# The sums of w2's magnitudes: all 32 tiles on VectorE instead of the even ones alone

**Profile.** The page is one execution under the profiler, slowest core; times in us unless marked ns, Lnnn a source line. Parts: engine busy times, 40 slices in busy tenths (PEclk is TensorE's granted clock), DMA queues, the critical chain, the costliest instruction groups (busy, mean ns, idle before and its releaser), DMA issues.

```text
span 2120.7 us, 31582 instructions; the slowest of 8 cores (2109.0 to 2120.7 us)
## 1 busy us (share of the span) xinstructions
PE 1994.7 (94%) x9388; PEld 934.4 (44%) x9388; DVE 1521.9 (72%) x2458; ACT 884.9 (42%) x1137; POOL 451.6 (21%) x792
## 2 busy tenths in 40 slices
PE   4668987599999999999999999999999999999997
PEld 3445532244444444444444444444444444444443
DVE  6824896477777878687777879687777778785616
ACT  6776612324435252525344352515243342525241
POOL 1110175512113131302122121303021121312101
PEclk9889998899999999999999999999999999999999
DMA  8859543445455362736354563726353644624331
GB/s 248 251 145 247 173 112 137 132 94 184 90 199 120 122 192 85 209 93 197 78 199 100 170 148 100 211 88 200 98 184 85 208 100 152 162 90 159 95 120 40
DMA packets 254839, 308.35 MB, mean 145 GB/s; under 512 B 135080, under 2 KB 194638, under 8 KB 254416
## 3 DMA queue, kind: packets, MB, share of 16 engines
q1 hardware_dynamic: 254672, 306.33, 49.3%
HBM read 232.88 MB, written 41.94 MB: 130 GB/s over the span
## 4 chain that ended last, share of the span: by engine, by line
PE 87%; DVE 5%; issue 3%; ACT 2%; POOL 1%; DMA 1%; SPq 1%; DVEq 0%; POOLq 0%; ACTq 0%
PE pb L698 41%; PE pc L760 24%; PE pt L760 10%; PE pc L667 5%; PE pb L647 4%; PE pt L613 2%; DVE raw L1153 1%; DVE raw L1155 1%; ACT xs L888 1%; DVE xs L1259 1%; POOL wst L528 1%; DMA wst<-w 1%; DVE pool L1251 0%; ACT gel L894 0%; DMA xl<-x 0%
## 5 line engine op out<-in xcount | busy, mean ns | idle before, releaser
L975 ACT ACTIVATE gel<-pb,b1col,a1col 128x512 f16<-128x512 f32 x512 | 396.6, 775 | 496.6 <-PE pb L698 496.2
L473 POOL TENSOR_SCALAR te<-mv 128x1 f32<-128x1 f32 x256 | 130.3, 509 | 1570.5 <-DVE mv L1330 910.2
L698 PE MATMUL pb<-n2fm,w1r 128*128 128x512 bf16 x1856 | 424.5, 387 | 40.5 <-ACT gel L975 32.6
L760 PE MATMUL pc<-w2r,gel 128*128 128x512 fp8e4 x1440 | 325.5, 379 | 0.0
L698 PEld LDWEIGHTS pb<-n2fm,w1r 128*128 128x128 fp8e4 x1856 | 184.4, 100 | 264.4 <-issue 58.7
L698 PE MATMUL pb<-n2fm,wst 128*128 128x512 bf16 x1344 | 292.4, 379 | 0.0
L968 ACT COPY pool<-pc 128x512 f32<-128x512 f32 x90 | 52.7, 585 | 411.0 <-PE pc L760 411.0
L760 PEld LDWEIGHTS pc<-w2r,gel 128*128 128x128 f16 x1440 | 140.9, 98 | 169.9
L929 ACT ACTIVATE pool<-pool,rsn 128x1024 f32<-128x1024 f32 x127 | 156.6, 1233 | 139.1 <-POOL rsn L478 139.1
L698 PE MATMUL pb<-n2fm,w2r 128*128 128x512 bf16 x896 | 202.0, 379 | 0.0
L698 PEld LDWEIGHTS pb<-n2fm,wst 128*128 128x128 fp8e4 x1344 | 131.5, 98 | 158.5
(11 more groups left out here) (148 smaller groups left out, 2426.4 us busy)
## 6 DMA issues: line engine op xcount, KB each, us to landing
xs<-x SPq DMA_DIRECT2D x64, 512.0 KB, 9.1
out<-xs SPq DMA_DIRECT2D x63, 512.0 KB, 3.9
xl<-x SPq DMA_DIRECT2D x60, 512.0 KB, 5.2
w1r<-scr_w SPq DMA_DIRECT2D x58, 512.0 KB, 6.2
wst<-scr_cw SPq DMA_DIRECT2D x45, 512.0 KB, 9.2
w1r<-scr_cw SPq DMA_DIRECT2D x45, 512.0 KB, 4.0
wst<-scr_w SPq DMA_DIRECT2D x42, 512.0 KB, 5.1
gel<-w SPq DMA_DIRECT2D x32, 512.0 KB, 6.6
```

The costliest lines, as they stand in the source:

```text
L473: e.tensor_scalar(te[:, k:k + 1], mv[:, 2 * k + 1:2 * k + 2], EPS, None, ALU.add, ALU.bypass).then_inc(gp_done, 1)
L698: mm = e.matmul(pb[hb % 2][:, :], w[:, k, hbq * 128:(hbq + 1) * 128], n2fm[:, k * T:(k + 1) * T], start=(k == 0), stop=(k == 7))
L760: mm = e.matmul(dst, gel[:, blk * T + m * 128:blk * T + (m + 1) * 128], rhs, start=(k == 0 and name in ("p1", "p2", "p5", "p4")), stop=(k ...
L975: e.activation(gel[:, hb * T:(hb + 1) * T], pb[hb % 2][:, :], AF.Gelu, bias=b1col[:, hb:hb + 1], scale=a1col[:, hb:hb + 1]).then_inc(act_d ...
```

**Starting point.**

| what | value |
|---|---|
| median of 3 runs | 2119.43 us |
| the profiled execution's own time | 2122.35 us |
| its span (core 1, the slowest of 8) | 2120.7 us |
| PE busy | 1994.7 us (94%) |
| DVE busy | 1521.9 us (72%) |
| ACT busy | 884.9 us (42%) |
| 150 to 175 us: PE, DVE, ACT busy; DMA share | 18.0, 6.7, 20.3 us; 0.97 |
| 200 to 225 us: PE, DVE, ACT busy; DMA share | 23.5, 21.4, 19.0 us; 0.65 |
| 225 to 252 us: PE, DVE, ACT busy; DMA share | 26.3, 20.0, 19.7 us; 0.59 |

**Computes.**

```python
def _binarize(w):                                  # w1: 4096 x 1024, w2: 1024 x 4096
    alpha = jnp.mean(jnp.abs(w), axis=1, keepdims=True)
    return alpha * jnp.sign(w)                     # (value; the rest is for gradients)

def _L0_ffn_ref(x, w1, b1, w2, b2):
    h = jnp.einsum('bsd,hd->bsh', x, _binarize(w1)) + b1
    h = jax.nn.gelu(h, approximate=False)
    return jnp.einsum('bsh,dh->bsd', h, _binarize(w2)) + b2

# x: 16 x 4096 x 1024
x = x + _layernorm(_attn(_layernorm(x)))           # _attn: a linear recurrence over the 4096 steps
x = x + _layernorm(_L0_ffn_ref(_layernorm(x), w1, b1, w2, b2))
```

**Modification.** The odd tiles' sums of w2 go to VectorE's reduction. In VectorE's program each odd tile's sum stands right behind the even one's; the waits on the last sum are moved to VectorE's own count, and `ffn2` gets a wait on the last signs.

```diff
         def by_dve(j):
-            return j >= 32 and j % 2 == 0
+            return j >= 32
...
                 if hb == 0:
                     if m == 0:
                         e.wait_ge(act_done, A_["gelu", 0, 29])
+                    if m == 0:
+                        e.wait_ge(act_done, A_["wsgn", 63, 1])
...
                 if v == 1 and m == 3:
-                    e.wait_ge(act_done, A_["wabs", 63])
+                    after(V_["wabs", 63])
...
-            wabs(32, 34)
+            wabs(32, 33, 34, 35)
             if NU > 1:
                 stats1(1, 2)
-            wabs(36)
+            wabs(36, 37)
             if NU > 1:
                 stats1(1, 3)
-            wabs(38, 40)
-            wabs(42)
+            wabs(38, 39, 40, 41)
+            wabs(42, 43)
             if NU > 1:
                 for i in range(4):
                     dterm(1, i)
                 umul(1, 0)
-            wabs(44)
+            wabs(44, 45)
             if NU > 1:
                 umul(1, 1)
-            wabs(46)
+            wabs(46, 47)
             if NU > 1:
                 tail(1, 0)
                 umul(1, 2)
-            wabs(48, 50)
+            wabs(48, 49, 50, 51)
             if NU > 1:
                 tail(1, 1)
                 umul(1, 3)
-            wabs(52)
+            wabs(52, 53)
             if NU > 1:
                 tail(1, 2)
-            wabs(54)
+            wabs(54, 55)
             if NU > 1:
                 tail(1, 3)
                 carry(1)
-            wabs(56, 58)
+            wabs(56, 57, 58, 59)
             if NU > 1:
                 mix(1, 0)
-            wabs(60)
+            wabs(60, 61)
             if NU > 1:
                 mix(1, 1)
-            wabs(62)
+            wabs(62, 63)
             if NU > 1:
                 x1(1, 0)
                 mix(1, 2)
                 mix(1, 3)
 
-            e.wait_ge(act_done, A_["wabs", 63])
+            after(V_["wabs", 63])
```

**Effect.** Change in run time: +0.66%.

| | before | after |
|---|---|---|
| median of four runs | 2121.25 us (2119.43 to 2124.54) | 2137.05 us (2132.96 to 2256.3) |
| ratio to before | 1 | 1.0066, 95% interval 1.0043 to 1.009 |
| span of the slowest core, profiled | 2120.7 us (core 1) | 2131.3 us (core 7) |
| mean of the eight cores' spans | 2115.0 us | 2125.3 us |

In the changed kernel's run of 2256.3 us half of the cores had a lower granted clock than the others; such runs, of any kernel here, are left out of the ratios and of the means over runs.

A forecast was written before the change was run, and what follows sets the result against it. TensorE's stretch from 149 to 252 us was taken as not held by ScalarE but delayed by VectorE's in-order program, with 19.5 us more reductions. 4 + 2.5 + 4.3 - 1.5 = 9.3 us, a little absorbed: 2128 us, 2120.5 to 2136.

The forecast's parts named there:

- Nothing much is won on ScalarE (1.5 us): Between 149 and 252 us, TensorE waits 4.9 us for signs, mostly not because of the sums; 1.5 us gained.
- Tile 51's sum holds up the scans, 4.2 us, and tiles 53 and 55 add 2.4: On VectorE, unit 1's scans begin at 215.08 instead of 210.85 us; the last ys comes at 235.1 instead of 228.49.
- `c_tile(1, 0)` starts 4 us late: On TensorE, c_tile(1, 0), which began at 231.17 us, starts 4 us late because the last ys comes late.
- Late buffers cost 2.5 us more, at tile 60: Tile 60's load waits for tile 56's sum, which stands behind the late scans on VectorE: 2.5 us more.
- Tile 63's sum in front of `mix(1, 2)`, 4.3 us: VectorE, before ffn2: tile 63's sum waits for transposes until 248.73 us; mix(1, 2) starts at 253.0, 4.3 us later.
- A little is absorbed later: After mix(1, 2): what follows hangs on VectorE, later stages are TensorE's; a little of the 9.3 us is absorbed.
- The strongest counter-case: After 262 us waits absorb most delay; ScalarE's freed 20 us help around 160: 2119 us; faster 0.05, within 0.2% 0.14.

**Why the prediction was nearly right.**

The forecast was 2128 us, 9.3 us more by its sum, with a range of 2120.5 to 2136. The measured ratio gives 14.0 us more (9.1 to 19.1) over a median of 2119.43 us, 2133.4 us, near the upper end of that range; the median of the changed kernel's own runs, 2137.05 us, stands just above it, beside 2121.25 us for the kernel before in the same comparison. In the profiled executions the loss is 10.3 us as a mean of the cores.

The main cause: between TensorE's first `b_group` of unit 1 (the matmuls that make what unit 1's scans work on) and the start of `ffn2`, VectorE became the engine that sets the time. The odd tiles' sums of that stretch (11 instructions, 13.2 us) stand in its program ahead of unit 1's scans and mixes, which TensorE needs; VectorE's idle time fell by only 2.9 us, and the stretch grew by 10.35 us on the slowest core, 10.3 us as the mean of eight. TensorE, which waited for VectorE nowhere there before, waits 4.8 us for it, and 3.8 us in place of 0.2 for tiles that are loaded late. With the eight sums of tiles 49 to 63 put back on ScalarE the loss is gone: 1.0005 times the time before (0.9993 to 1.0016).

Step by step:

- *Nothing much is won on ScalarE (1.5 us).* Right in its direction, and too high. TensorE's waits for signs did fall, from 4.9 to 3.7 us on the slowest cores, but no time came of it: the stretch ahead of the first `b_group` is 32.2 us after 32.9, and with the odd sums left out on both engines the kernel was no faster than before (1.0018, 1.0 to 1.0036). The Trainium skill, page "Perfetto Trace Analysis", section "Optimizing Scalar/DVE Operations", says that for work which either engine can do, handing some to ScalarE may make sense when VectorE is saturated. The traces agree, in the reverse direction: VectorE, busy for 46.74 of 62.70 us, could not take 13.2 us more without making TensorE wait, while ScalarE, busy for 44.90, did the odd tiles' sums with TensorE idle for only 2.8 us.
- *Tile 51's sum holds up the scans, 4.2 us, and tiles 53 and 55 add 2.4.* Right. Counted from the first `b_group`, the scans behind it began at 23.2 us before and at 27.5 after, and the last ys (what `c_tile` multiplies) ended at 40.9 and 47.9 us: 4.3 and 7.0 us later, forecast 4.2 and 6.6. The Trainium skill, page "PSUM — Partial Sum Buffer", section "Engine vs sequencer instructions", calls VectorE's queue strictly first in, first out; the trace agrees, with 2.34 us of idle time in front of tile 51's sum while the scans, whose input VectorE had written before, stood behind it.
- *`c_tile(1, 0)` starts 4 us late.* Right: 43.6 and 48.1 us after the first `b_group` on the slowest cores, 4.5 us.
- *Late buffers cost 2.5 us more, at tile 60.* This step failed. With a fifth staging buffer for w2's tiles TensorE waited for no tile any more (0.0 us against 3.8), and the stretch was nearly as long as with four, 73.0 against 73.5 us: its wait for ys grew from 0.8 to 4.4 us instead. Late loads and late scans run side by side, and the sum counted them one after the other.
- *The missing piece.* `c_tile` starts 4.5 us late and `ffn2` waits 4.0 us more; the other 1.8 us of the 10.3 come between the two. On four cores (2, 3, 6, 7) they are TensorE's clock: on the slowest, `c_tile(1, 0)` took 1.89 us before and 3.56 us after, behind waits of 1.65 us for a tile and 1.15 us for ys. The windows view of the changed kernel (core 7) shows the clock ahead of these waits, in `c_tile`, and at the start of `ffn2`, behind the wait of 3.97 us:

```profile
225.00:232.00 7.00, 5.35 (x33) 3.05 (x31) 6.84 (x10) 3.50 (x6) 0.00 (x0) 1.00 0.49 151
233.54:237.10 3.56, 3.56 (x9) 1.27 (x10) 3.04 (x9) 0.00 (x0) 0.00 (x0) 0.52 0.10 39
...
258.46:262.00 3.54, 3.54 (x9) 1.28 (x10) 3.07 (x5) 0.16 (x1) 1.25 (x4) 0.50 0.00 0
```

  The seventh quantity is the granted clock: 1.00, the level of 2.4 GHz, ahead of the waits; 0.52 and 0.50, near the level of 1.2 GHz, behind them. In `c_tile` that is 1.7 us on this core. On the other four cores `c_tile` ran at 1.00; there waits for late tiles of 1.9 to 3.4 us, behind `c_tile` (cores 0, 4, 5) or ahead of it (core 1), stand in its place. With the fifth buffer the late tiles are gone, and `c_tile` runs at 0.52 to 0.60 on all eight cores: the one price took the other's place. At the start of `ffn2` (42 matmuls in 12.08 us, before 9.23) the lost 2.85 us show no more in the next stage, 38.1 us to unit 2's first `b_group` against 37.5, since that `b_group` waits for VectorE in both kernels (5.73 us on the slowest core before, 3.51 after).
- *Tile 63's sum in front of `mix(1, 2)`, 4.3 us.* Right: `ffn2` waited 3.97 us, the same on all eight cores.
- *A little is absorbed later.* Nothing is: from `ffn2`'s start to the end the mean grew by 0.8 us.

That the sum came within 1 us of the profiled loss (9.3 for 10.3) is in part luck: 2.5 us for loads and 1.5 us of gain, which were not to be had as counted, leave 1.0 us where the traces have 1.8 us of another origin.

The strongest counter-case was that later waits absorb the delay and ScalarE's freed 20 us shorten the load-bound stretch. It is refuted: what follows `ffn2`'s start took 0.8 us more and not less, and the stretch ahead of the first `b_group` was shorter by 0.7 us only.

What stays open is how much of the loss is the places of the sums and how much is VectorE's work as such. With the odd sums cut to 8 columns, places kept, the stretch keeps 8.5 of its 10.3 us; with the same number of reductions added to the kernel before, on data that is always there, it grows by 6.0; with all sums on VectorE, the later odd ones moved behind the scans and mixes, and a fifth buffer, it grows by 4.0, and the whole kernel by 6.2 us as a mean of the cores (2.9 to 9.5; the slowest core took 1.0046 times the time before). So the places count for most in the traces, and no order tried here was free.

**What to carry to other kernels.**

Judge an engine's room by the stretch and by the order of its program, not by its share of the whole span: VectorE was busy for 72% of the span and for 75% of this stretch, and still only 2.9 of 13.2 us of new work went into idle time. An instruction moved to another engine's queue brings its wait along, and everything behind it there waits too, so look for what the next instruction on that queue releases. And when two delays run side by side (a late load and a late operand), the longer one is the price, not the sum; taking one away shows it.

**What the runs showed of the hardware.**

TensorE's wait cost more than its own time. On the slowest core of the changed kernel, behind idle stretches of 1.15 us (with another of 1.65 shortly before) and of 3.97 us, its granted clock was 0.52 and 0.50, where it had been 1.00, and 8 matmuls of `c_tile` took 3.56 us in place of 1.89. In the first 3.54 us of `ffn2`, behind the 3.97 us, the granted clock was 0.50 to 0.69 on the eight cores; before the change, with no such wait, it was 1.00 on all. It does not fall every time: with the odd sums cut to 8 columns the wait was 3.02 us, and behind it the clock was 1.00 on three cores and 0.50 to 0.60 on five.
